# A two-layer transformer kernel on one core: setups merged and moved, softmax sums kept dense, spreads written as transposes

## The diff under test

- The three setups in front of projection 0 and the second attention setup are gone as blocks. Their loads, memsets and small computations stand inside projection 0: what the first norm needs first, the modulation products between two norms, masks, ones and V's clearing at the stage's end. The order of the loads is new, and batches 2 to 7 of x share one semaphore. Q, K and V's buffers live through both attentions, so their constant parts are set once.
- The DRAM slots of the experts are zeroed in eight pieces during projection 0 and no longer in a block ahead of the gate.
- Both projections issue the loads of the first three attention units in their fourth batch.
- `pack` brings back one row of sums for each head, as 128x64 numbers. One reciprocal of 128x64 replaces four of 128x128. `spread_inverse` stores the result and loads it eight times repeated. `invert_sums`, `normalise`, `output`, `out_project` and `residual` stand up to one unit later.
- `norm_spread` and `spread_norms` use `pe.transpose` in place of `pe.matmul`.
- The local layers' loads are issued at the start of local input; their memsets and products follow the norm in the same block.

```diff
+def start_sync(g, sp):          # x[0], mean_w, ident, cT, wmod, x[1], wq, pcol, rope, bv, x[2..7], masks, wo, bo
+def start_tensor(g, pe):        # the 12 modulation products, now in bank 7
+    pe.wait_ge(s["mod_loaded"], 16)
+    pe.wait_ge(s["vector"], 3)
+def start_gpsimd(g, pool):
+    pool.memset(g.minus_half[:, :], -0.5).then_inc(s["half"], 1)
+    pool.memset(g.osum[:, :], 0.0).then_inc(s["zeros"], 1)
...
+    pool.memset(g.K[64:RM, :, :, :], 1.0).then_inc(g.as_["ones_set"], 1)
+    pool.wait_ge(g.as_["ones_set"], 1)
 def norm_spread(g, pe, m):
-        mm = pe.matmul(g.bank[1][:, c * P:(c + 1) * P], g.nrstd[:, m % 2, c:c + 1].broadcast_to([P, P]),
-                       g.ident[:, :], start=True, stop=True, skip_group_check=True)
+        mm = pe.transpose(g.bank[1][:, c * P:(c + 1) * P], g.nrstd[:, m % 2, c:c + 1].broadcast_to([P, P]),
+                          g.ident[:, :])
 def project(g, layer):          # sync
+            if layer == 0:
+                start_sync(g, sp)
+                sp.wait_ge(g.ss["zeros"], 1)
             for it in range(lo, hi):
+                if layer == 0:
+                    n = E * CAP // P // B
+                    sp.dma_start(g.slots.rearrange("(p r) c -> p r c", p=P)[:, it * n:(it + 1) * n, :],
+                                 g.osum[:, 0:C].unsqueeze(1).broadcast_to([P, n, C])).then_inc(g.ss["zeroed"], 16)
+                if it == lo + 3:
+                    sp.wait_ge(g.parts_stored[0], (lo // 2 + 1) * 2 * PARTS * 16)
+                    sp.wait_ge(g.as_["ones_set"], 1)
+                    for u in range(3):
+                        load_unit(g, sp, layer, lo, u)
...
 def project(g, layer):          # tensor, after norm_variance
+                    if it == lo - 2:
+                        start_tensor(g, pe)
 def project(g, layer):          # gpsimd and vector, behind their last batch
+            if layer == 0:
+                later_gpsimd(g, pool)        # ones_w, zero, V = 0, V's ones
+            if layer == 0:
+                later_vector(g, dve, step)   # gates of mod, temperature, identb, mask
 def attend(g, layer):
-                sp.dma_start(g.spack[:, :], rows[:, D:2 * D, :]).then_inc(s["sums_packed"], 16)
+                sp.dma_start(g.spack[:, :], rows[:, D, :].rearrange("r (j n) -> r j n", j=D))\
+                    .then_inc(s["sums_packed"], 16)
+            def spread_inverse(i):
+                at = g.s_dram[i - 1]
+                sp.wait_ge(s["inverted"], i)
+                sp.dma_start(at.rearrange("r (j n) -> (r j) n", j=D), g.sinv[:, :]).then_inc(s["inv_stored"], 16)
+                sp.wait_ge(s["inv_stored"], i * 16)
+                sp.dma_start(g.inverse[:, :], at.unsqueeze(1).broadcast_to([H, D, N])).then_inc(s["inverse"], 16)
...
+                    if q == 1 and not first:
+                        spread_inverse(i)
-            for u in range(3):
-                load(lo, u)
-                            if (q, k, h) == (2, 0, 2) and not first:
-                                out_project(i, i * 4 + 3)
+                            if (q, k, h) == (3, 0, 2) and not first:
+                                out_project(i, i * 4 + 4)
-                        if (q, k) == (1, 3) and not first:
+                        if (q, k) == (2, 3) and not first:
                             normalise(i)
-                        if (q, k) == (2, 2) and not first:
+                        if (q, k) == (3, 1) and not first:
                             residual(i)
-            def invert_sums(i, c):
-                dve.reciprocal(g.inverse[:, c * P:(c + 1) * P], g.spack[:, c * P:(c + 1) * P]).then_inc(s["inverse"], 1)
+            def invert_sums(i):
+                dve.wait_ge(s["sums_packed"], i * 16)
+                dve.wait_ge(s["inv_stored"], (i - 1) * 16)
+                dve.reciprocal(g.sinv[:, :], g.spack[:, :]).then_inc(s["inverted"], 1)
-                            if q == 1 and k < 2 and h % 2 == 1 and not first:
-                                invert_sums(i, 2 * k + h // 2)
+                            if (q, k, h) == (1, 2, 1) and not first:
+                                invert_sums(i)
 def setup_experts(g):
-            pool.memset(g.htok[:, :, :], 0.0).then_inc(s["zeros"], 1)
...
-            sp.dma_start(rows[:, 0:n, :], g.htok[:, :, :]).then_inc(s["zeroed"], 16)
-            sp.dma_start(rows[:, n:, :], g.htok[:, 0:E * CAP // P - n, :]).then_inc(s["zeroed"], 16)
 def local_input(g, h_out):
+            local_setup_sync(g, sp)          # at the start of the block
...
+            local_setup_gpsimd(g, pool)      # behind the last norm_power
...
+            local_setup_vector(g, dve)       # behind the last finish
```

More of the change, by code:

```diff
@@ L84, in setup @@
     g.x = g.sb("x_all", [P, B, N])
[L85 to L147, removed]
@@ new lines, in setup @@
+    g.cT = g.sb("cT", [P, 2, B])
+    g.sil = g.sb("sil", [P, 2, B])
+    g.mod_tmp = g.sb("mod_tmp", [P, 4, 2 * B])
+    g.wmod = g.sb("wmod", [P, 2, 6 * C])
+    g.minus_half = g.sb("minus_half", [P, 2 * CH])
+    g.xnc = g.sb("xc_norm", [P, 2, N])
+    g.nvar = g.sb("n_var", [P, 2, CH])
+    g.nrstd = g.sb("n_rstd", [P, 2, CH])
+    g.sq = g.sb("sq", [P, N])
+    g.xh = g.sb("xh", [P, N])
+    g.h = g.sb("h", [P, 2, N])
+    g.ns = {n: g.sem("n_" + n) for n in (
+        "mean", "xc", "sq", "var", "veps", "rstd", "rstd_psum", "xh", "h")}
@@ new lines, in setup @@
+    g.ss = {n: g.sem("s_" + n) for n in (
+        "norm_loaded", "c_loaded", "mod_loaded", "qk_loaded", "rest_loaded", "vector", "exp", "products", "half",
+        "zeros", "zeroed", "cleared")}
+    g.x_loaded = [g.sem(f"x_loaded{b}") for b in range(3)]
+def start_sync(g, sp):
+    s, ins = g.ss, g.ins
+    sp.dma_start(g.x[:, 0, :], ins["xT"][0]).then_inc(g.x_loaded[0], 16)
+    for dst, src in ((g.mean_w[:, :], ins["mean_w"]), (g.ident[:, :], ins["ident"])):
+        sp.dma_start(dst, src).then_inc(s["norm_loaded"], 16)
+    sp.dma_start(g.cT[:, :, :], ins["cT"]).then_inc(s["c_loaded"], 16)
+    sp.dma_start(g.wmod[:, :, :], ins["wmod"]).then_inc(s["mod_loaded"], 16)
+    sp.dma_start(g.x[:, 1, :], ins["xT"][1]).then_inc(g.x_loaded[1], 16)
+    for dst, src in ((g.wq[:, :, :, :], ins["wqkv"]), (g.pcol[:, 0:5], ins["pcol"]), (g.rope[:, :, :], ins["rope"]),
+                     (g.bv[:, :], ins["bv"])):
+        sp.dma_start(dst, src).then_inc(s["qk_loaded"], 16)
+    for b in range(2, B):
+        sp.dma_start(g.x[:, b, :], ins["xT"][b]).then_inc(g.x_loaded[2], 16)
+    for dst, src in ((g.maskf[:, :, :], ins["masks"]), (g.wo[:, :, :], ins["wo"]), (g.bo[:, :], ins["bo"])):
+        sp.dma_start(dst, src).then_inc(s["rest_loaded"], 16)
@@ new lines, in start_scalar @@
+def start_scalar(g, act):
+    act.wait_ge(g.ss["c_loaded"], 16)
+    act.activation(g.sil[:, :, :], g.cT[:, :, :], ACT.Exp, scale=-1.0).then_inc(g.ss["exp"], 1)
+def start_tensor(g, pe):
+    s = g.ss
+    pe.wait_ge(s["mod_loaded"], 16)
+    pe.wait_ge(s["vector"], 3)
+    for layer in range(2):
+        for j in range(6):
+            at = 16 * j + 8 * layer
+            mm = pe.matmul(g.bank[7][:, at:at + B], g.wmod[:, layer, j * C:(j + 1) * C],
+                           g.sil[:, layer, :], start=(layer + j == 0), stop=True, skip_group_check=True)
+    mm.then_inc(s["products"], 1)
@@ new lines, in start_gpsimd, with later_gpsimd @@
+def start_gpsimd(g, pool):
+    s = g.ss
+    pool.memset(g.minus_half[:, :], -0.5).then_inc(s["half"], 1)
+    pool.memset(g.osum[:, :], 0.0).then_inc(s["zeros"], 1)
+    pool.wait_ge(s["half"], 1)
+    pool.wait_ge(s["zeros"], 1)
+    pool.memset(g.K[64:RM, :, :, :], 1.0).then_inc(g.as_["ones_set"], 1)
+    pool.wait_ge(g.as_["ones_set"], 1)
+def later_gpsimd(g, pool):
+    s = g.ss
+    pool.memset(g.ones_w[:, :], 1.0)
+    pool.memset(g.zero[:, :], 0.0).then_inc(s["cleared"], 1)
+    pool.memset(g.V[:, :, :, :], 0.0).then_inc(s["cleared"], 1)
+    pool.wait_ge(s["cleared"], 2)
+    pool.memset(g.V[:, :, :, :].rearrange("p u c (h w) -> p (u c h) w", w=VW)[:, :, D:2 * D], 1.0)\
+        .then_inc(s["cleared"], 1)
+    pool.wait_ge(s["cleared"], 3)
@@ new lines, in in_turn, with step, start_vector, shift_and_scale @@
+def in_turn(g, dve, done):
+    def step(i):
+        done[0] += 1
+        i.then_inc(g.ss["vector"], 1)
+        dve.wait_ge(g.ss["vector"], done[0])
+    return step
+def start_vector(g, dve, step):
+    s, sil = g.ss, g.sil[:, :, :]
+    dve.wait_ge(s["exp"], 1)
+    step(dve.tensor_scalar(sil, sil, 1.0, None, ALU.add))
+    step(dve.reciprocal(sil, sil))
+    step(dve.tensor_tensor(sil, sil, g.cT[:, :, :], ALU.mult))
+def shift_and_scale(g, dve, step):
+    dve.wait_ge(g.ss["products"], 1)
+    step(dve.tensor_copy(g.mod[:, :, :], g.bank[7][:, 0:96].rearrange("p (j b) -> p j b", j=6)))
+    for j in (1, 4):
+        step(dve.tensor_scalar(g.mod[:, j, :], g.mod[:, j, :], 1.0, None, ALU.add))
@@ new lines, in later_vector @@
+def later_vector(g, dve, step):
+    tmp = g.mod_tmp
+    for j in (2, 5):
```

(96 more changed lines are left out.)

102 lines of the change are left out of this document (32 added, 70 removed).

## The computation

```python
mod = silu(c) @ wmod                        # per layer: shift, scale, gate, twice
h = layernorm(x) * (1 + ca) + sa
x = x + ga * attention(h)                   # layer 0: causal, 16 heads of 8, one K and V head, rotary
h = layernorm(x) * (1 + cb) + sb            # layer 1: q, k divided by their norm, all heads, not causal
x = x + gb * second(h)                      # layer 0: 8 experts, top-1, capacity 640
                                            # layer 1: 2 local-attention layers, window 64, gated ffn
```

## Baseline

| | |
|---|---|
| median of 3 runs | 2292.05 us (2290.27 to 2292.25) |
| profiled execution, its own time | 2298.75 us |
| profiled execution, span | 2297.2 us |
| TensorE matmul / VectorE / ScalarE / GpSimd busy | 80% / 61% / 51% / 40% |
| mean granted TensorE clock | 0.868 of full speed |
| 0 to 33.6 us (the three setups), TensorE busy | 5.26 us |
| 33.6 to 126 us (projection 0), TensorE / VectorE busy | 66.67 / 56.72 us |
| 147 to 505 us (attention 0), TensorE / VectorE busy | 331.59 / 241.05 us |
| 505 to 537 us (its drain, expert setup), TensorE busy | 5.22 us |
| 960 to 1396 us (attention 1), TensorE / VectorE busy | 412.23 / 346.48 us |
| 1412 to 1477 us (local input), TensorE / VectorE busy | 41.39 / 16.03 us |
| 1477 to 1498 us (local setup), TensorE busy | 0 us |
| 1498 to 2297 us (local layers), TensorE / VectorE busy | 728.34 / 612.31 us |

### Profiler output for the unedited kernel

How to read it: one execution, slowest core, us unless ns; L and a number is a source line. 1 busy time by engine, 2 the same in 40 slices (tenths; PEclk the granted TensorE clock), 3 DMA queues, 4 the chain that set the end, 5 groups by cost and what they waited for, 6 DMA issues and landing times. The chain is left out here.

```text
span 2297.2 us, 42126 instructions
## 1 busy us (share of the span) xinstructions
PE 1841.7 (80%) x12868; PEld 957.6 (42%) x12868; DVE 1394.0 (61%) x2418; ACT 1174.3 (51%) x2826; POOL 922.2 (40%) x1067
## 2 busy tenths in 40 slices
PE   4859999976438459499999995469999999999996
PEld 3524444424326337122222222335555555555552
DVE  2846776741301224278888881257888888888882
ACT  0325665650013115167776672047677767776772
POOL 2613444431230347201111110157666666666660
PEclk9958997985569759589999997579999999999996
DMA  2212221111022202212222110211111111111110
GB/s 81 87 54 69 70 78 62 67 58 48 12 78 87 57 15 70 72 56 76 79 83 78 71 59 33 99 27 30 37 40 39 34 37 37 44 35 35 32 45 12
DMA packets 84401, 125.57 MB, mean 55 GB/s; under 512 B 12496, under 2 KB 47315, under 8 KB 84048
## 3 DMA queue, kind: packets, MB, share of 16 engines
q1 hardware_dynamic: 82256, 120.19, 16.3%
q0 software_dynamic: 2048, 4.16, 0.6%
HBM read 65.89 MB, written 42.99 MB: 47 GB/s over the span
## 5 line engine op out<-in xcount | busy, mean ns | idle before, releaser
L914 DVE TENSOR_REDUCE M_sb<-banks 128x1 f32<-128x512 f32 (+3 forms) x1024 | 539.0, 582 | 205.3 <-PE banks L714 114.6
L800 ACT ACTIVATE probs_sb<-banks 128x512 f32<-128x512 f32 (+3 forms) x1024 | 474.4, 520 | 239.6 <-PE banks L740 235.5
L711 PE MATMUL banks<-K_sb,Q_sb 72*128 72x512 bf16 (+3 forms) x1024 | 371.7, 369 | 84.6 <-DMA K_sb<-qk_dram 53.8
L740 PE MATMUL banks<-Q_sb,K_sb 75*128 75x512 bf16 (+3 forms) x1024 | 356.6, 355 | 3.6 <-ACT probs_sb L800 3.5
L755 PE MATMUL banks<-probs_sb,V_sb 128*32 128x512 f32 (+3 forms) x2048 | 248.8, 556 | 9.1 <-issue 5.3
L711 PEld LDWEIGHTS banks<-K_sb,Q_sb 72*128 72x128 bf16 x1024 | 102.8, 101 | 362.6 <-DVE M_sb L914 209.2
L1753 ACT ACTIVATE l_p_sb<-banks,l_nb_sb,l_inv_sb 128x128 f32<-128x128 f32 x512 | 228.0, 465 | 12.9 <-DVE l_nb_sb L1925 12.7
L1839 POOL TENSOR_TENSOR l_pn_sb<-l_p_sb,l_rs_sb 128x512 f32<-128x512 f32 x128 | 150.0, 1172 | 149.7 <-DVE l_rs_sb L1931 148.2
L1831 POOL TENSOR_TENSOR l_inv_sb<-l_clip_sb,l_minus_half_sb 128x16 f32<-128x16 f32 x64 | 186.2, 2910 | 57.1 <-DVE l_clip_sb L1900 55.2
L1824 POOL TENSOR_TENSOR l_ts_sb<-l_t_sb 128x1024 f32<-128x1024 f32 x64 | 153.3, 2395 | 41.2 <-DVE l_t_sb L1879 24.3
L223 ACT ACTIVATE sq_sb<-xc_norm_sb 128x512 f32<-128x512 f32 x32 | 20.1, 628 | 272.0 <-DVE xc_norm_sb L216 272.0
(11 more groups left out here) (204 smaller groups left out, 3543.3 us busy)
## 6 DMA issues: line engine op xcount, KB each, us to landing
Q_sb<-qk_dram SPq DMA_DIRECT2D x192, 96.0 KB
o_dram<-osum_sb SPq DMA_DIRECT2D x64, 256.0 KB, 4.1
l_vs_sb<-l_vt_sb SPq DMA_DIRECT2D x112, 128.0 KB, 2.3
qk_dram<-parts_sb SPq DMA_DIRECT2D x96, 128.0 KB
K_sb<-qk_dram SPq DMA_DIRECT2D x32, 288.0 KB
spack_sb<-o_dram SPq DMA_DIRECT2D x16, 256.0 KB, 3.6
opack_sb<-o_dram SPq DMA_DIRECT2D x16, 256.0 KB, 3.7
ew_sb<-in_ew SPq DMA_DIRECT2D x16, 256.0 KB, 3.0
```

Of the source, the lines that this page charges most:

```text
L711: mm = pe.matmul(out[:, 0:width], g.Q[0:RK, slot, h, k * P:(k + 1) * P], g.K[0:RK, slot, hk(h), 0:width], start=True, stop=not causal)
L740: pe.matmul(SB[ring % 3][:, t0:N], g.K[0:RM, q, hk(h), k * P:(k + 1) * P], g.Q[0:RM, q, h, t0:N], start=True, stop=True).then_inc(s["b_sco ...
L800: act.activation(g.probs[:, k, h, t0:N], SB[ring % 3][:, t0:N], ACT.Exp, scale=scale)\
L914: dve.reduce_max(g.M[:, u % 2, k, h:h + 1], SA[ring % 3][:, 0:width], AX.X, negate=True)\
```

## Forecast, written ahead of the run

Stages with full stops between them bound the kernel, inside a stage only its tightest chain. Savings of 71 us between and 66 us inside stages, less 4 us given back, made 133 us: forecast 2160 us, range 2120 to 2205.

## Timing with the edit

Change in run time: -3.9%.

The changed kernel took 2201.01 us (median of 4, 2199.0 to 2203.82) beside 2291.16 us before in the same session: ratio 0.9606, 95% interval 0.9583 to 0.963, so 90 us or 3.9% less. The profiled execution took 2199.45 us with a span of 2197.5 us; TensorE 81%, VectorE 62%, ScalarE 53%, GpSimd 41% busy, granted clock 0.882.

What follows compares the result with a forecast made beforehand.

Steps and rivals of the forecast that it cites:

- a gain of 25 us: Both projections: 13 us from first units' Q and K loads at the handoffs, perhaps 12 us from cheaper spreads.
- The start, 23 us less: Before projection 0: first mean matmul, at 33.63 us, could start near 5 us; 5 us of modulation products join the chain.
- The second attention setup 11 us: Ahead of the second projection: the same memset block goes, about 11 us saved.
- the slot clearing ahead of the gate 11 us: Ahead of the gate: clearing held TensorE back 14.05 us, about 3 of them the old drain; 11 us saved.
- The local layers' loads under the norm 13 us: Before the local layers: of 22.59 us idle, about 13 are loads that now run under the norm stage.
- its eight spreads 8 us: Local input: spreads in its chain, 8 batches at 1 us each; gate and local input together 16 us.
- Spreads: Transposes replace matmuls: gate and local input 8 batches each at 1 us, 16 us; the two projections perhaps 12 more.
- First units' loads inside the projections, 13 us won at the handoffs: Q and K of the first three units load during projections: 8 us for second attention, 5 for the causal one.
- The slot zeroing: Slot clearing moved from ahead of the gate: 11 us gained there, no separate cost in projection 0 named.
- Reciprocals a narrow block on VectorE, 20 us in attention 1 and 18 in attention 0: Both attentions: reciprocals shrink to an eighth, gaining 20 us in the second attention and 18 us in the causal one.
- Some 4 us given back, 1 us of it in each of the two drains: Cost: one more DRAM round trip in each drain, 1 us each, plus sync queue issuing; 4 us in all.
- The strongest way to the other side: Sums' round trip late in 16 batches stops GpSimd and TensorE's maxima 9 us each: 144 us lost, 2303 us; slower 0.02.

## Looking back

### Why the prediction was right in its direction and 41 us too hopeful

The forecast was 2160 us, 132 us less than before, with a range of 2120 to 2205. Measured were 2201 us, 90 us less: in the range, near its edge. The main cause of the gain is idle time between stages that is gone: 23.3 + 9.9 + 11.0 + 13.4 us, 58 us of the trace. The dense sums brought 39 us and the spreads 18 us, each by what undoing it cost; half or more of what the sums brought is TensorE at its higher clock, because VectorE's reciprocals no longer stop it (below). In the projections, where a gain of 25 us had been counted with the handoffs, 13.8 us were lost. That error, 39 us, is about the size of the whole miss of 41 us; the others cancel each other. (The two profiled executions differ by 99.3 us, the medians by 90; parts of the trace are compared with parts, totals by ratios.)

- *The start, 23 us less.* The first projection matmul came at 23.2 us instead of 46.5: 23.3 us. Right.
- *The second attention setup 11 us, the slot clearing ahead of the gate 11 us.* Measured 10.9 to 1.0 us, 9.9 less, and 27.1 to 16.1 us, 11.0 less. Right.
- *The local layers' loads under the norm 13 us, its eight spreads 8 us.* The part fell from 86.3 to 65.7 us, 20.6; with the spreads as matmuls again it took 72.9 us, so the spreads are 7.2 us and the loads 13.4 us. Right.
- *Spreads (a norm's number per token, copied over all partitions by TensorE) in the gate 8 us, in both projections perhaps 12 us.* Putting the matmuls back cost 7.4 us there, and 1.4 and 4.3 us in the projections, so those 12 us were 5.7 at most to be seen: parts of equal code differ by 4 us between the traces. That the spread is for part of the time not in the projections' chain is likely and not shown. From the kernel before to the changed one the gate part fell by 3.2 us only.
- *First units' loads inside the projections, 13 us won at the handoffs.* This is the step that failed. TensorE's idle time ahead of the first score did fall, from 27.0 to 22.4 us and from 26.9 to 18.1 us, 13.4 us together. The handoffs, from the issue of the last store to the first score, shrank from 14.6 to 7.1 us and from 17.6 to 7.5 us, 17.6 us together. But the 12 loads stood in the fourth batch ahead of its stores; ScalarE then waited 16.7 us in projection 0 and 18.8 us in projection 1 for a buffer of the split Q and K, of which there are 2, until its stores had landed. Projection with handoff went from 91.0 to 104.1 us and from 128.5 to 129.1 us. With the loads put back to the attention stages alone the kernel took 2191 us, 0.9545 of the kernel before on the same chip against 0.9606, 14 us faster than the changed kernel. The forecast had 4 us for the sync queue's issuing and for the drains together. The queue's issue time (9.9 and 14.8 us for 12 loads) and the stores' wait behind the loads were both left out: issuing six stores took 12.2 and 17.8 us there, and 5.3 and 4.5 us with the loads put back.
- *The slot zeroing was counted as free once inside projection 0.* With it moved to the start of the gate stage, where the DMA was all but idle (busy share 0.06 and less in the changed kernel), the ratio was 0.9565, 9 us faster. In the part itself it is 4.6 us; the rest of the 9 us is not placed. With both the loads and the zeroing moved away, projection 0 took 92.4 us, against 91.0 before the change and 104.1 with both inside: the two account for nearly its whole loss.
- *Reciprocals a narrow block on VectorE, 20 us in attention 1 and 18 in attention 0.* The two attentions fell by 20.0 and 33.4 us. With wide sums and four reciprocals put back alone the kernel lost 39 us again (ratio 0.9777), 14.2 and 24.8 us of it in the two: the sum of 38 us was about right and its split was not.
- *The same step counts VectorE's saved time alone.* That is not all of the gain. In attention 0 TensorE waited 15.3 us for VectorE's maxima before, 5.6 us after and 17.4 us with wide sums again. Behind most groups of reciprocals its clock fell from the higher to the lower level (2.4 to 1.2 GHz), and it was busy with the same 2702 matmuls for 339.6, 312.4 and 327.9 us, at a mean granted clock of 0.88, 0.96 and 0.92. That is 27 us of attention 0's 33.4; in attention 1, where the clock was at 0.94 before and 0.96 after, it is 10 us of 20. Attention 0 gained more where the clock had fallen more often: behind five of its seven groups of reciprocals, in attention 1 behind two of seven. With wide sums again attention 0 still took 8.6 us less than before the change, at the higher clock of 0.92 against 0.88; why the same reciprocals cost less clock there is not shown. That the cost is the reciprocals' length, and not that the steps stand too early, is shown by wide sums at the new, later places: ratio 0.9763, no better, and a clock of 0.89 in attention 0. The reciprocals shrank to a seventh, not to an eighth (26.5 to 3.8 us).
- *Some 4 us given back, 1 us of it in each of the two drains.* The drains grew by only 0.5 us each: the store and reload of the inverse takes 4.8 us (467.76 to 472.58 us), but the packed sums land 1.6 us earlier, and 2.8 us of reciprocal are saved.
- *No term for the local layers, whose code did not change.* They grew by 7.3 us: a VectorE multiply there took 798 ns in place of 734 ns, 64 times, in every kernel with narrow sums and in none with wide ones. That is 4.1 us; why is not shown.
- *The strongest way to the other side, GpSimd stopped 9 us a batch by the sums' round trip.* No row stood behind the 9 us, and it did not happen: both attentions are faster, and GpSimd waited for the reloaded inverse 1.7 us in all in attention 1, 4 times, where before it had waited 44.8 us for the reciprocals.

On the queue, the trace first: in projection 0 six stores took 4.27 us to issue in the first batch and 12.24 us behind the loads, in projection 1 4.25 and 17.8 us. The Trainium skill, "DMA: Bandwidth & Descriptors", section "Queues, rings and completion order", says that a DMA engine takes the descriptors of one issuing engine's row in ring order; by that rule, stores behind 12 loads have to wait, and the trace agrees: ScalarE stood still for 16.7 and 18.8 us. That the loads caused it is shown by their removal; how the wait divides between issue and transfer is not shown.

### What to carry to other kernels

A prefetch put into a running stage shares its queue with that stage's stores: place it behind the last store that someone waits for, or count the issue time (9.9 and 14.8 us for 12 loads here) against the slack of the buffers. Look for work on the engine that paces a loop which is repeated over equal data: sums that stand eight times cost seven times the reciprocal here, and a DRAM round trip off the chain was cheaper. Price a stop of TensorE by the granted clock behind it too: in attention 0 some 10 us fewer of stops came with 27 us less of busy time for the same matmuls. Between stages that stop fully, each microsecond of setup was worth a microsecond, and it could be forecast from one row of idle time.

### What the hardware showed that was not expected

In attention 0 of the kernel before, TensorE's granted clock fell from 1.00 to 0.50 five times just after TensorE had stopped for 1.0 to 1.8 us for maxima that a reciprocal held up. It stayed low for 3 to 17 us each time, so a reciprocal of 0.95 us on VectorE also slowed the matmuls that came well after it. With the sums wide again and no wait for them on VectorE, it fell behind six of seven groups. It did not fall behind every such stop: in the kernel before, two of seven groups left it high, and why is not shown.

A tiny VectorE instruction took 3.48 us, where the same one took 0.17 us before. Timeline of the changed kernel, where it stands across the end of GpSimd's memset of K (1.51 to 8.43 us), and after it, timeline of the kernel before:

```profile
1.51 6.92 POOL L143 MEMSET K_sb<- 11x8192 bf16 x1
...
4.99 3.48 DVE L171 TENSOR_SCALAR sil_sb<-sil_sb 128x16 f32<-128x16 f32 x1 [4.99 <-ACT sil_sb L122]
...
8.50 0.25 DVE L172 RECIPROCAL sil_sb<-sil_sb 128x16 f32<-128x16 f32 x1
```

```profile
8.18 0.17 DVE L133 TENSOR_SCALAR sil_sb<-sil_sb 128x16 f32<-128x16 f32 x1
```

It ended 0.04 us after the memset. Behind it stood the first centring, ready at 6.66 us and run at 9.00 us, so the blocked instruction held the start by up to 2.3 us. At the end of projection 0 the same shows again: 128x16 instructions of 1.04 to 1.08 us beside GpSimd's subtractions, 3.01 us beside its next ones and the V memset.

The Trainium skill, "SBUF — State Buffer", section "SBUF: two separate sides", says that a GpSimd instruction and a VectorE one in a mode that uses both its ports take their shared pair as an exclusive lock, for the whole instruction, and that the other blocks. By that rule the short one ends with the long one, and the trace agrees (8.47 against 8.43 us), if the short one runs in such a mode, which no row shows; no run here moved the memset.
